# Full scores of the probing attention: rounded, stacked products replaced by plain fp32 products of sixteen rows in four row groups

## The chip, the cores and the metric

The kernel runs on 8 cores of one Trainium2 chip, four batches of the input on each core, with no traffic between cores. The metric is the device time in microseconds (us) of the slowest core.

## The reference

Input x has 32 batches of 375 tokens with 128 channels. A layer of attention with eight heads of sixteen channels comes first. For every head the full score matrix is needed, only to choose the rows that count:

```python
qkv = (x @ qkv_w + qkv_b).reshape(B, N, 3, H, dk)          # H = 8, dk = 16, N = 375
scores = jnp.einsum('bhnd,bhmd->bhnm', q, k) * scale
M = jnp.max(scores, axis=-1) - jnp.mean(scores, axis=-1)
_, top_idx = jax.lax.top_k(M, int(N * 0.25))               # 93 rows of each head
attn = softmax(jnp.where(row_sel[..., None], scores, -1e9), axis=-1)
```

Rows that are not chosen get equal weights. Then follow an output projection, layernorm, a feed-forward block, layernorm, a convolution of width 3, max-pooling by 2, elu and layernorm; a second attention with distance logits; and a mixture of eight experts of which two count per token. The change touches only the computation of `scores` and of their row maxima.

## The kernel before, in words

All engines follow one list, `ORDER`: a word such as `s2` is one step of the stage `s` (scores) for batch 2. Each engine runs the words for which it has work, in this order, and waits on semaphores where data comes from another engine. The stages that matter here are `a` (`project`: queries and keys of a batch), `s` (`scores`), `c` (`choose`: top 93 rows, 12 rounds of eight maxima on VectorE, `c0` for batches 0 and 1, `c1` for 2 and 3), `h` (`rows_of_qv`), `f` (`attention` on the chosen rows), later `k` (rest of the layer), `w` and `m` (experts). The beginning of the list, to the point where the last scores are done, is

```
a0 a0 a0 a0 a0 s0 s0 a0 s0 s0 a0 s0 s0 s0 a1 s0 a1 s0 s0 a1 s0 a1 s0 s1 s1 a1 s1 s1 a1 s1 s1 a1 s1 s1 s1 s1 s1 s1
a2 c0 a2 a2 a2 c0 c0 c0 s2 a2 c0 a2 s2 c0 a2 s2 c0 s2 a3 a3 c0 c0 c0 c0 a3 s2 a3 a3 s2 a3 s2 s2 a3 c0 s2 s2 s2 h0
c0 c0 s2 h0 s3 s3 h1 s3 s3 s3 h1 f0 s3 f0 s3 s3 s3 f0 s3 f0 s3 s3 f1 f0 c1 ...
```

In `project` TensorE turns x (three transposes), multiplies it with the query weights and, with its mean taken off, with the key weights (plain fp32, one product each of 128 rows and 376 columns; lines 446 and 448). ScalarE rounds each result to the high part in the fast format fp32r (lines 776, 778); a product with minus the identity (line 454) leaves the remainder, which is rounded to the low part (781, 783). For each of the four pairs of heads six fp32r products with 0/1 matrices (line 467) lay the parts of sixteen channels one under the other, and ScalarE copies them to `q_stack` and `k_stack` (789, 791), a ring of five pairs. A score tile of 125 rows and 375 columns is then one fp32r product over 128 rows (line 482), in which the stacked parts give the exact sum of all partial products. A batch has 24 tiles. VectorE reduces each tile to its row maxima (line 1093). Batches 0 and 1 use four PSUM banks in turn, so that a tile waits for the reduction of the tile four before it; batches 2 and 3 use banks 2 and 3, and a tile waits for the one two before it. A step of `s` has two tiles. `choose` (1099 to 1109) starts when the 48 tiles of two batches are reduced.

## Time and profile before

| | us |
|---|---|
| time before, median of 3 runs | 358.73 (358.68 to 362.59) |
| profiled execution, span of its slowest core (core 4) | 356.3 |
| median time less that span (the profiled execution's own time is not recorded apart) | 2.4 |
| spans of the 8 cores | 346.5 to 356.3 |
| TensorE busy on core 4 | 291.5 (82%) |
| VectorE busy on core 4 | 246.8 (69%) |
| ScalarE busy on core 4 | 176.5 (50%) |

Times in the rows are microseconds from the start of the span, unless marked ns. PE is TensorE's matrix product, PEld its weight load, DVE VectorE, ACT ScalarE, POOL GpSimd, SP the queue that issues most transfers. PEclk is the granted TensorE clock as a share of full speed. Ends of matrix products are modelled and overlap the next start, so a series is read from start to start. A plain fp32 product appears as two records, an fp32r product as one.

### The profile page before, as it was taken

How to read it: one execution, taken by the hardware profiler on the slowest of the kernel's cores; microseconds unless marked ns; L12 is line 12 of the kernel's file. 1: busy time of each engine (PE TensorE's matmuls, PEld its weight loads, DVE VectorE, ACT ScalarE, POOL GpSimd, SP SyncE). 2: the span in 40 equal slices, each digit the busy share in tenths (PEclk: the TensorE clock that was granted, in tenths of full speed). 3: DMA queues.
4: the chain of work that ended last, by engine and by line, in shares of the span. 5: the costliest groups of instructions: out<-in, count | busy, mean ns of one | idle time of the engine just before them, and what ended most of it. 6: DMA issues, size and time to landing. Idle time of an engine off the chain costs nothing.

```text
span 356.3 us, 4345 instructions; the slowest of 8 cores (346.5 to 356.3 us)
## 1 busy us (share of the span) xinstructions
PE 291.5 (82%) x1376; PEld 229.8 (64%) x1376; DVE 246.8 (69%) x624; ACT 176.5 (50%) x386; POOL 155.5 (44%) x149
## 2 busy tenths in 40 slices
PE   1998887787889978897999767995959956999971
PEld 0677463555559758565967744683939845799950
DVE  4199879888796896786786877278791788226640
ACT  2465345533121525563245355875728751599910
POOL 8200100003650591147367565547364762298830
PEclk9999878989896986999899658899878996699985
DMA  4367000001100000100240001200000000040000
GB/s 109 93 168 238 1 1 0 2 1 47 41 2 0 3 0 5 68 18 0 60 178 0 3 0 76 97 2 0 1 1 2 0 0 2 23 173 2 0 0 22
DMA packets 9732, 12.81 MB, mean 36 GB/s; under 512 B 2048, under 2 KB 6268, under 8 KB 9712
## 3 DMA queue, kind: packets, MB, share of 16 engines
q1 hardware_dynamic: 9712, 12.56, 10.8%
q8 instruction: 11, 0.18, 0.2%
q14 instruction: 9, 0.07, 0.1%
HBM read 12.12 MB, written 0.43 MB: 35 GB/s over the span
## 4 chain that ended last, share of the span: by engine, by line
PE 50%; DVE 29%; issue 9%; ACT 5%; POOL 4%; DMA 1%; POOLq 1%; SPq 0%; ACTq 0%; DVEq 0%
PE ps L718 7%; DVE maxes L1093 5%; PE ps L482 5%; DVE xn L1156 4%; PE ps L467 4%; PE ps L563 4%; PE ps L538 3%; PE ps L703 2%; PE ps L704 2%; PE ps L705 2%; POOL rstd L986 2%; PE ps L576 2%; PE ps L606 2%; DVE choose_rows L1109 2%; DVE top_i L1107 2%
## 5 line engine op out<-in xcount | busy, mean ns | idle before, releaser
L1057 POOL TENSOR_TENSOR moe_hidden_lo<-moe_hidden,moe_hidden_hi 128x752 fp32r<-128x752 f32 x32 | 57.4, 1804 | 26.2 <-ACT moe_hidden L933 26.1
L1093 DVE TENSOR_REDUCE maxes<-ps 125x1 f32<-125x375 f32 x96 | 46.7, 542 | 14.5 <-PE ps L482 13.5
L482 PE MATMUL ps<-k_stack,q_stack 128*125 128x376 f32 x96 | 33.1, 408 | 11.5 <-DVE maxes L1093 8.7
L932 ACT ACTIVATE moe_hidden_hi<-ps,mb 128x376 fp32r<-128x376 f32 x64 | 37.5, 585 | 5.7 <-PE ps L705 5.5
L933 ACT ACTIVATE moe_hidden<-ps,mb 128x376 f32<-128x376 f32 x64 | 37.7, 589 | 0.0
L986 POOL TENSOR_TENSOR rstd<-veps,mhalf 94x2 f32<-94x2 f32 (+1 forms) x20 | 15.4, 768 | 47.8 <-DVE veps L1150 47.6
L1013 POOL TENSOR_SCALAR place<-shape_consts,idx_col 96x376 fp32r<-96x376 f32 x28 | 34.2, 1234 | 0.0
L482 PEld LDWEIGHTS ps<-k_stack,q_stack 128*125 128x125 f32 x96 | 18.0, 197 | 23.6 <-DVE maxes L1093 21.1
L718 PE MATMUL ps<-moe_hidden_hi,mw_lo 128*128 128x376 f32 x64 | 24.0, 374 | 5.1 <-DVE gated L1319 4.7
L995 POOL TENSOR_TENSOR q_lo<-qraw,q_hi 125x384 fp32r<-125x384 f32 x4 | 4.3, 1078 | 53.3 <-ACT q_hi L831 53.3
L703 PE MATMUL ps<-h2n_hi,mw_lo 128*128 128x376 f32 x64 | 25.0, 390 | 0.6 <-ACT gateT L917 0.6
L704 PE MATMUL ps<-h2n_lo,mw_hi 128*128 128x376 f32 x64 | 23.1, 360 | 0.0
L705 PE MATMUL ps<-h2n_hi,mw_hi 128*128 128x376 f32 x64 | 23.0, 359 | 0.0
L718 PE MATMUL ps<-moe_hidden_lo,mw_hi 128*128 128x376 f32 x64 | 23.0, 359 | 0.0
L718 PE MATMUL ps<-moe_hidden_hi,mw_hi 128*128 128x376 f32 x64 | 22.8, 356 | 0.0
L849 ACT ACTIVATE ex<-ps 125x384 f32<-125x384 f32 x24 | 11.4, 489 | 17.2 <-PE ps L551 17.0
L551 PE MATMUL ps<-qsel,kTc 128*125 128x384 f32 x48 | 18.5, 511 | 0.3 <-ACT ex L849 0.3
L1319 DVE TENSOR_TENSOR gated<-ps,gate_bc 128x376 f32<-128x376 f32 x14 | 7.6, 546 | 15.3 <-PE ps L718 15.3
L563 PEld LDWEIGHTS ps<-v,ex 125*96 125x96 f32 x192 | 17.6, 171 | 0.8 <-ACT ex L849 0.5
L1323 DVE TENSOR_TENSOR moeT<-moeT,gated 128x376 f32<-128x376 f32 x14 | 17.7, 1268 | 0.5
L563 PE MATMUL ps<-v,ex 125*96 125x17 f32 x192 | 17.6, 241 | 0.3 <-ACT ex L849 0.3
L467 PE MATMUL ps<-k_part,stacking 128*128 128x376 f32 x64 | 16.3, 381 | 1.3 <-ACT k_stack L791 1.3
(218 smaller groups left out, 718.0 us busy)
## 6 DMA issues: line engine op xcount, KB each, us to landing
mw<-in_W SPq DMA_DIRECT2D x1, 2048.0 KB, 8.3
gate_bc<-gate_scratch SPq DMA_DIRECT2D x2, 752.0 KB, 6.8
idx_bc<-top_idx_scratch SPq DMA_DIRECT2D x4, 375.0 KB
gate_bc<-gate_scratch SPq DMA_DIRECT2D x2, 564.0 KB, 5.5
x<-in_x SPq DMA_DIRECT2D x4, 187.5 KB
shape_consts<-in_consts SPq DMA_DIRECT2D x1, 579.0 KB
w<-in_ffn_w SPq DMA_DIRECT2D x2, 256.0 KB
stacking_loaded<-in_stacking SPq DMA_DIRECT2D x4, 96.0 KB, 2.4
```

The lines of the kernel that those rows point to most:

```text
L467: last = mm(ps[:, bank, 0:NE], sel_r[:, p, 2 * k + part, :], parts[n][part][:], start=(part == 0), stop=(part == 1))
L482: mm(ps[0:TP, score_bank(n), 0:NE], q_stack[:, pair % RING, TP * t:TP * t + TP], k_stack[:, pair % RING, h % 2, :], start=True, stop=True) ...
L563: last = mm(ps[0:S, 7, VW * h:VW * h + VW], ex[0:TP, t, S * h:S * h + S], v[w][0:TP, t, VW * h:VW * h + VW], start=(t == 0), stop=(t == NT ...
L703: mm(bank, mw1_lo[:, e, cols], h2n_hi[g][:], start=True, stop=False)
L704: mm(bank, mw1_hi[:, e, cols], h2n_lo[g][:], start=False, stop=False)
L705: mm(bank, mw1_hi[:, e, cols], h2n_hi[g][:], start=False, stop=True).then_inc(M["hidden"], 1)
L718: last = mm(ps[:, OUTPUT_BANKS[g][e % len(OUTPUT_BANKS[g])], 0:n2], w2_part[:, e, f, :], h_part[e % 2][:, f, :], start=(f == 0 and part == ...
L932: fn(mh_hi[e % 2][:, f, :], bank, ACT.Relu, bias=bias)
L933: fn(mh[e % 2][:, f, :], bank, ACT.Relu, bias=bias).then_inc(M["relu"], 1)
L1013: last = g_.tensor_scalar(place[:, h, :], kc[0:S, K_ROW:K_ROW + NE], idx_col[:, H * b + h:H * b + h + 1], None, ALU.is_equal)
L1057: g_.tensor_tensor(mh_lo[e % 2][:, fs, :], mh[e % 2][:, fs, :], mh_hi[e % 2][:, fs, :].bitcast(F32), ALU.subtract).then_inc(M["low"], 1)
L1093: vv.tensor_reduce(maxes[0:TP, b, i:i + 1], ps[0:TP, score_bank(n), 0:N], AX.X, ALU.max).then_inc(A["maxed"], 1)
```

## The change

`project` makes queries and keys in another layout. The weights of a head are copied by VectorE, once, to 32 columns of which sixteen are zero (`w4`), so one product gives four heads, each in a row group of 32 partitions (`q4`, `k4`, plain fp32). There are two such products for queries and two for keys, and ScalarE copies four results of 375 columns. The rounding, the remainders, the 0/1 matrices, their load and their rounding, and the ring of stacks go. A score tile becomes one plain fp32 product over the sixteen rows of its head at partitions 32j. For batches 0 and 1 a step makes two tiles, of two neighbouring heads in two row groups and two banks; one reduction takes both banks, and a pair waits for the reduction two pairs before. For batches 2 and 3 tiles stay single, in banks 2 and 3. The query bias is laid out by four small loads. `ORDER` is the same; `project` has fewer steps, and the words left over do nothing.

```diff
-        minus_id = sb("minus_id", [128, 128], F32R)
+        w4 = {n: sb(f"w{n}_quads", [128, H, 32]) for n in "qk"}
+        bq4 = sb("bq_quads", [128, QG])
...
-        q_stack, k_stack = passing([("q_stack", [128, RING, NE]), ("k_stack", [128, RING, 2, NE])])
+        q4, k4 = passing([("q_quads", [128, B, QG, NE]), ("k_quads", [128, B, QG, NE])], F32)
...
-            (kc[:], a["consts"]),
+            (kc[:], a["consts"]), (e8[:], a["stacking"]),
...
-            sp.wait_ge(s_sel, 1)
-            for p in range(HP):
-                rows = slice(2 * DK * p, 2 * DK * p + 2 * DK)
-                sp.dma_start(sel_f[rows, NSEL * 128 * p:NSEL * 128 * p + NSEL * 128], a["stacking"]).then_inc(s_sel, 16)
+            sp.wait_ge(s_b4_clear, 1)
+            for j in range(QH):
+                sp.dma_start(bq4[32 * j:32 * j + DK, :],
+                             a["early"][:, P_BQ:P_BQ + 1].rearrange("(g j d) o -> j d (g o)", g=QG, j=QH)[j],
+                             allow_slow_non_contiguous=True).then_inc(s_b4, 16)
...
-                    pe.wait_ge(A["k_stack"], HP * b)
+                    pe.wait_ge(A["k_quads"], b)
                 for t in range(NT):
                     last = tr(ps[:, 4, TP * t:TP * t + TP], x[0:TP, b, t, :], ident[0:TP, 0:TP])
                 last.then_inc(A["x_turned"], 1)
                 yield
-                pe.wait_ge(s_end, 1 + B)
                 pe.wait_ge(A["xT"], b + 1)
                 if b:
-                    pe.wait_ge(A["q_lo"], b)
-                    pe.wait_ge(A["k_lo"], b)
-                mm(ps[:, 5, 0:NE], wqkv[:, 0:C], xT[:, b, :], start=True, stop=True).then_inc(A["q_proj"], 1)
+                    pe.wait_ge(A["q_quads"], b)
+                else:
+                    pe.wait_ge(s_w4, 2)
+                for g, bank in ((0, 5), (1, 6)):
+                    last = mm(ps[:, bank, 0:N], w4["q"][:, QH * g:QH * g + QH, :], xT[:, b, 0:N], start=True, stop=True)
+                last.then_inc(A["q_proj"], 1)
+                yield
                 pe.wait_ge(A["xcT"], b + 1)
-                mm(ps[:, 6, 0:NE], wqkv[:, C:2 * C], xcT[b][:], start=True, stop=True).then_inc(A["k_proj"], 1)
-                yield
-                if b == 0:
-                    pe.wait_ge(s_minus, 1)
-                for n, bank in (("q", 5), ("k", 6)):
-                    pe.wait_ge(A[n + "_hi"], b + 1)
-                    mm(ps[:, bank, 0:NE], minus_id[:], parts[n][0][:], start=False, stop=True,
-                       skip_group_check=True).then_inc(A[n + "_rem"], 1)
-                yield
-
-                if b == 0:
-                    pe.wait_ge(s_sel_ready, 1)
-                for p in range(HP):
-                    for n, banks in (("q", (7,)), ("k", (4, 5))):
-                        if HP * b + p:
-                            pe.wait_ge(A[n + "_stack"], HP * b + p)
-                        pe.wait_ge(A[n + "_lo"], b + 1)
-                        for k, bank in enumerate(banks, start=("q", "k").index(n)):
-                            for part in range(2):
-                                last = mm(ps[:, bank, 0:NE], sel_r[:, p, 2 * k + part, :], parts[n][part][:],
-                                          start=(part == 0), stop=(part == 1))
-                        last.then_inc(A[n + "_pair"], 1)
-                    yield
+                for g, bank in ((0, 7), (1, 4)):
+                    last = mm(ps[:, bank, 0:N], w4["k"][:, QH * g:QH * g + QH, :], xcT[b][:, 0:N], start=True, stop=True)
+                last.then_inc(A["k_proj"], 1)
+                yield
 
             def scores(b):
-                for i in range(TILES):
-                    n = TILES * b + i
-                    back = 4 if b < BG else 2
-                    if n >= back:
-                        pe.wait_ge(A["maxed"], n - back + 1)
-                    h, t = divmod(i, NT)
-                    pair = HP * b + h // 2
-                    pe.wait_ge(A["q_stack"], pair + 1)
-                    pe.wait_ge(A["k_stack"], pair + 1)
-                    mm(ps[0:TP, score_bank(n), 0:NE], q_stack[:, pair % RING, TP * t:TP * t + TP],
-                       k_stack[:, pair % RING, h % 2, :], start=True, stop=True).then_inc(A["scores"], 1)
-                    if i % 2:
-                        yield
+                pe.wait_ge(A["q_quads"], b + 1)
+                pe.wait_ge(A["k_quads"], b + 1)
+                if b >= BG:
+                    for i in range(TILES):
+                        pe.wait_ge(A["maxed"], PAIRS * BG + max(TILES * (b - BG) + i - 1, 0))
+                        g, t, j = i // (QH * NT), i // QH % NT, i % QH
+                        rows = slice(32 * j, 32 * j + DK)
+                        mm(ps[0:TP, 2 + i % 2, 0:N], q4[rows, b, g, TP * t:TP * t + TP], k4[rows, b, g, 0:N],
+                           start=True, stop=True).then_inc(A["scores"], 1)
+                        if i % 2:
+                            yield
+                    return
+                for g in range(QG):
+                    for t in range(NT):
+                        for half in range(2):
+                            n = PAIRS * b + 2 * (NT * g + t) + half
+                            if n >= 2:
+                                pe.wait_ge(A["maxed"], n - 1)
+                            for j in (2 * half, 2 * half + 1):
+                                rows = slice(32 * j, 32 * j + DK)
+                                last = mm(ps[0:TP, j, 0:N], q4[rows, b, g, TP * t:TP * t + TP], k4[rows, b, g, 0:N], start=True, stop=True)
+                            last.then_inc(A["scores"], 1)
+                            yield
 
             def choose(g):
 
-                pe.wait_ge(A["maxed"], TILES * BG * (g + 1))
+                pe.wait_ge(A["maxed"], (PAIRS + TILES * g) * BG)
...
-                    act.wait_ge(A["q_pair"], HP * b)
-                    act.wait_ge(A["k_pair"], HP * b)
                 act.wait_ge(A["q_proj"], b + 1)
-                fn(parts["q"][0][:], ps[:, 5, 0:NE], ACT.Identity, bias=bqT).then_inc(A["q_hi"], 1)
+                if b == 0:
+                    act.wait_ge(s_b4, 16 * QH)
+                for g, bank in ((0, 5), (1, 6)):
+                    last = fn(q4[:, b, g, 0:N], ps[:, bank, 0:N], ACT.Identity, bias=bq4[:, g:g + 1])
+                last.then_inc(A["q_quads"], 1)
+                yield
                 act.wait_ge(A["k_proj"], b + 1)
-                fn(parts["k"][0][:], ps[:, 6, 0:NE], ACT.Copy).then_inc(A["k_hi"], 1)
-                yield
-                act.wait_ge(A["q_rem"], b + 1)
-                fn(parts["q"][1][:], ps[:, 5, 0:NE], ACT.Identity, bias=bqT).then_inc(A["q_lo"], 1)
-                act.wait_ge(A["k_rem"], b + 1)
-                fn(parts["k"][1][:], ps[:, 6, 0:NE], ACT.Copy).then_inc(A["k_lo"], 1)
-                yield
-                for pair in range(HP * b, HP * b + HP):
-                    if pair >= RING:
-                        act.wait_ge(A["scores"], 2 * NT * (pair - RING + 1))
-                    act.wait_ge(A["q_pair"], pair + 1)
-                    fn(q_stack[:, pair % RING, :], ps[:, 7, 0:NE], ACT.Copy).then_inc(A["q_stack"], 1)
-                    act.wait_ge(A["k_pair"], pair + 1)
-                    fn(k_stack[:, pair % RING], ps[:, 4:6, 0:NE], ACT.Copy).then_inc(A["k_stack"], 1)
-                    yield
+                for g, bank in ((0, 7), (1, 4)):
+                    last = fn(k4[:, b, g, 0:N], ps[:, bank, 0:N], ACT.Copy)
+                last.then_inc(A["k_quads"], 1)
+                yield
 
             def part_weights(k):
                 e = k % E
                 if k == 0:
                     act.wait_ge(s_w1, 16)
-                    act.wait_ge(A["scores"], TILES * B)
+                    act.wait_ge(A["scores"], (PAIRS + TILES) * BG)
...
-            g_.memset(xT[:, :, N:NE], 0.0).then_inc(s_end, 1)
-            for u in range(B):
-                g_.memset(xcT[u][:, N:NE], 0.0).then_inc(s_end, 1)
...
-            vv.memset(sel_f[:], 0.0).then_inc(s_sel, 1)
+            vv.memset(bq4[:], 0.0).then_inc(s_b4_clear, 1)
+            for n in "qk":
+                vv.memset(w4[n][:], 0.0).then_inc(s_w4_clear, 1)
             dve.wait_ge(s_w0, 16 * len(early_loads))
-            vv.tensor_scalar(minus_id[:], ident, -1.0, None, ALU.mult).then_inc(s_minus, 1)
-            dve.wait_ge(s_sel, 1 + 16 * HP)
-            vv.tensor_copy(sel_r[:].rearrange("p a b c -> p (a b c)"), sel_f[:]).then_inc(s_sel_ready, 1)
-
+            dve.wait_ge(s_w4_clear, 2)
+            for k, n in enumerate("qk"):
+                vv.tensor_copy(w4[n][:, :, 0:DK], wqkv[:, C * k:C * k + C].rearrange("p (h d) -> p h d", d=DK)).then_inc(s_w4, 1)
             def single(ins):
 
                 cnt[0] += 1
@@ -1087,12 +1056,23 @@
                 dve.wait_ge(T["chain"], cnt[0])
 
             def scores(b):
-                for i in range(TILES):
-                    n = TILES * b + i
+                if b >= BG:
+                    for i in range(TILES):
+                        h, t = QH * (i // (QH * NT)) + i % QH, i // QH % NT
+                        dve.wait_ge(A["scores"], PAIRS * BG + TILES * (b - BG) + i + 1)
+                        vv.tensor_reduce(maxes[0:TP, b, NT * h + t:NT * h + t + 1], ps[0:TP, 2 + i % 2, 0:N], AX.X,
+                                         ALU.max).then_inc(A["maxed"], 1)
+                        if i % 2:
+                            yield
+                    return
+                for i in range(PAIRS):
+                    n = PAIRS * b + i
+                    g, t, half = i // (2 * NT), i // 2 % NT, i % 2
+                    h = QH * g + 2 * half
                     dve.wait_ge(A["scores"], n + 1)
-                    vv.tensor_reduce(maxes[0:TP, b, i:i + 1], ps[0:TP, score_bank(n), 0:N], AX.X, ALU.max).then_inc(A["maxed"], 1)
-                    if i % 2:
-                        yield
+                    vv.tensor_reduce(maxes[0:TP, b, NT * h + t:NT * (h + 2):NT], ps[0:TP, 2 * half:2 * half + 2, 0:N], AX.X,
+                                     ALU.max).then_inc(A["maxed"], 1)
+                    yield
```

## Rows read from the trace of the kernel before

**Rows 1.** The page: busy time of each engine over the span (share, instructions).
```profile
PE 291.5 (82%) x1376; PEld 229.8 (64%) x1376; DVE 246.8 (69%) x624; ACT 176.5 (50%) x386; POOL 155.5 (44%) x149
```

**Rows 2.** Busy time by stage: stretch, its length, each engine's busy time, clock, DMA.
```profile
0.00:17.70 17.70, 9.45 (x23) 6.40 (x24) 5.41 (x3) 6.75 (x14) 10.34 (x36) 1.00 0.37 99
17.70:42.60 24.90, 22.20 (x100) 16.13 (x99) 22.43 (x48) 12.97 (x25) 1.55 (x2) 0.98 0.50 147
42.60:103.40 60.80, 47.43 (x172) 30.72 (x170) 52.32 (x130) 23.94 (x53) 14.27 (x12) 0.87 0.04 14
```

**Rows 3.** Groups, 17.7 to 42.6: count, busy us, mean ns, idle before, releaser.
```profile
L1093 DVE TENSOR_REDUCE maxes<-ps 125x1 f32<-125x375 f32 x48 | 22.4, 540 | 9.0 <-PE ps L482 8.9
...
L467 PE MATMUL ps<-k_part,stacking 128*128 128x376 f32 x24 | 5.2, 340 | 0.0
```

**Rows 4.** The same groups, 42.6 to 103.4.
```profile
L1093 DVE TENSOR_REDUCE maxes<-ps 125x1 f32<-125x375 f32 x48 | 24.2, 543 | 5.5 <-PE ps L482 4.5
L482 PE MATMUL ps<-k_stack,q_stack 128*125 128x376 f32 x48 | 18.5, 430 | 9.9 <-DVE maxes L1093 8.7 <-ACT k_stack L791 1.0
```

**Rows 5.** Timeline of PE at the start: start, length, instruction, count, idle before.
```profile
8.61 1.59 PE L446 MATMUL ps<-xT,early 128*128 128x376 f32 x2 [0.82 <-ACT xT L765]
10.00 1.46 PE L448 MATMUL ps<-xcT,early 128*128 128x376 f32 x2
...
17.21 0.98 PE L482 MATMUL ps<-k_stack,q_stack 128*125 128x376 f32 x3
```

**Rows 6.** Timeline of ACT at the start.
```profile
11.50 0.48 ACT L778 ACTIVATE k_part<-ps 128x376 fp32r<-128x376 f32 x1 [0.68 <-PE ps L448]
11.88 0.57 ACT L781 ACTIVATE q_part<-ps,early 128x376 fp32r<-128x376 f32 x1
```

**Rows 7.** Timeline of DVE, 42.6 to 103: reductions, and one tiny operation.
```profile
49.45 1.00 DVE L1093 TENSOR_REDUCE maxes<-ps 125x1 f32<-125x375 f32 x2 [1.09 <-PE ps L482]
...
53.65 1.00 DVE L1093 TENSOR_REDUCE maxes<-ps 125x1 f32<-125x375 f32 x2 [1.60 <-PE ps L482]
...
66.73 2.08 DVE L1093 TENSOR_REDUCE maxes<-ps 125x1 f32<-125x375 f32 x4
69.47 2.08 DVE L1093 TENSOR_REDUCE maxes<-ps 125x1 f32<-125x375 f32 x4 [0.66 <-PE ps L482]
...
73.18 3.16 DVE L1093 TENSOR_REDUCE maxes<-ps 125x1 f32<-125x375 f32 x6
...
78.31 0.15 DVE L1127 TENSOR_SCALAR lam<-lam 128x1 f32<-128x1 f32 x1
...
80.30 2.08 DVE L1093 TENSOR_REDUCE maxes<-ps 125x1 f32<-125x375 f32 x4 [0.54 <-PE ps L482]
82.86 3.16 DVE L1093 TENSOR_REDUCE maxes<-ps 125x1 f32<-125x375 f32 x6 [0.48 <-PE ps L482]
85.94 1.67 DVE L1170 TENSOR_SCALAR pick<-idx_bc,shape_consts 125x768 fp32r<-125x768 f32 x3
```

**Rows 8.** Timeline of DVE, last reductions of batches 0 and 1.
```profile
34.36 7.38 DVE L1093 TENSOR_REDUCE maxes<-ps 125x1 f32<-125x375 f32 x16 [0.36 <-PE ps L482]
42.64 0.54 DVE L1099 COPY choose_rows<-ps 16x375 f32<-16x375 f32 x1 [0.89 <-PE ps L491]
```

**Rows 9.** Timeline of PE: score tiles two deep, then plain products.
```profile
73.79 0.89 PE L482 MATMUL ps<-k_stack,q_stack 128*125 128x376 f32 x2 [1.46 <-DVE maxes L1093]
74.86 0.89 PE L482 MATMUL ps<-k_stack,q_stack 128*125 128x376 f32 x2 [0.18 <-DVE maxes L1093]
...
81.63 0.81 PE L506 MATMUL ps<-xcT,early 128*128 128x375 f32 x2
```

**Rows 10.** Timeline of PE: products over 128 rows and over 64 rows in turn.
```profile
258.51 0.48 PE L652 MATMUL ps<-ka,qa 128*94 128x188 f32 x2
258.92 0.56 PE L653 MATMUL ps<-kk,ones_f 64*94 64x188 f32 x2
259.41 0.56 PE L652 MATMUL ps<-ka,qa 128*94 128x188 f32 x2
```

More of the change, by code:

```diff
@@ L20 @@
 H, DK = 8, 16
-HP = H // 2
+QG, QH = 2, 4
 TOP = max(1, min(int(N * 0.25), N - 1))
@@ L26 @@
 TILES = H * NT
+PAIRS = TILES // 2
 FF = 512
@@ L42 @@
 SELF_SLOT = S - 1
-NSEL = 6
-RING = 5
 CF, CK = 6, 19
@@ L93, in shape_constants @@
     k[:, K_M + 1] = p != SELF_SLOT
-    k[:, K_E8:K_E8 + E] = np.arange(E)[None]
     return k
 def stacking():
-    channel, row = np.arange(2 * DK)[:, None], np.arange(128)[None]
-    same = (channel // DK == row // (4 * DK)) & (channel % DK == row % DK)
-    copy = row % (4 * DK) // DK
-    blocks = [same & ((copy < 2) == high) for high in (True, False)]
-    for h in range(2):
-        blocks += [same & (row // (4 * DK) == h) & ((copy % 2 == 0) == high) for high in (True, False)]
-    return np.concatenate(blocks, axis=1).astype(np.float32)
+    return np.repeat(np.arange(E, dtype=np.float32)[None], 128, axis=0)
 def audio_tower(nc, a, out):
@@ L173, in audio_tower @@
         xneg = sb("xneg", [128, B])
-        parts = passing([(f"{n}_part{u}", [128, NE]) for n in "qk" for u in range(2)])
-        parts = {n: parts[2 * k:2 * k + 2] for k, n in enumerate("qk")}
         h2nT = [sb(f"h2nT{g}", [128, BG * NP]) for g in range(G)]
         gateT = [sb(f"gateT{g}", [128, BG * NP])[0:E] for g in range(G)]
-        q_stack, k_stack = passing([("q_stack", [128, RING, NE]), ("k_stack", [128, RING, 2, NE])])
+        q4, k4 = passing([("q_quads", [128, B, QG, NE]), ("k_quads", [128, B, QG, NE])], F32)
         mw1_hi = sb("mw1_hi", [128, E, FF], F32R)
         h2n_hi, h2n_lo = ([sb(f"h2n_{n}0", [128, BG * NP], F32R)] for n in ("hi", "lo"))
-        rest_of_stacks = sb("rest_of_stacks", [128, 3 * RING * NE - E * FF - 2 * BG * NP])
+        rest_of_stacks = sb("rest_of_stacks", [128, 2 * B * QG * NE - E * FF - 2 * BG * NP])
         maxes = sb("maxes", [128, B, H * NT])
@@ L195, in audio_tower @@
         vmean = [sb(f"vmean{w}", [S, C]) for w in range(2)]
-        sel_r, = passing([("stacking", [128, HP, NSEL, 128])])
         qraw, q_hi0, q_hi1, q_lo0, q_lo1, idx_bc, r1, *keys, v0, v1, qsel = passing(
@@ L286, in audio_tower @@
         s_set = sem("s_constants_set")
-        s_sel = sem("s_stacking_loaded")
-        s_sel_ready = sem("s_stacking_rounded")
-        s_minus = sem("s_minus_identity")
+        s_w4 = sem("s_weights_laid_by_quads")
+        s_w4_clear = sem("s_quads_of_weights_cleared")
+        s_b4_clear = sem("s_quads_of_biases_cleared")
+        s_b4 = sem("s_query_biases_laid_by_quads")
         s_lam = sem("s_lambda")
@@ L332, in audio_tower @@
         max_flat = max_dram.rearrange("(b h) s -> b (h s)", h=H)
-        def score_bank(n):
-            return n % 4 if n < TILES * BG else 2 + n % 2
         def rest_banks(i):
@@ L1296, in rest @@
                 for t in range(PT_):
-                    vv.tensor_scalar(gateA[w][0:PR, t, :], kc[0:PR, K_E8:K_E8 + E], i8f[w][0:PR, t, 0:1], p12[w][0:PR, t, 0:1],
+                    vv.tensor_scalar(gateA[w][0:PR, t, :], e8[0:PR, :], i8f[w][0:PR, t, 0:1], p12[w][0:PR, t, 0:1],
                                      ALU.is_equal, ALU.mult)
-                    last = vv.tensor_scalar(gateB[w][0:PR, t, :], kc[0:PR, K_E8:K_E8 + E], i8f[w][0:PR, t, 1:2], p12[w][0:PR, t, 1:2],
+                    last = vv.tensor_scalar(gateB[w][0:PR, t, :], e8[0:PR, :], i8f[w][0:PR, t, 1:2], p12[w][0:PR, t, 1:2],
                                             ALU.is_equal, ALU.mult)
```

16 lines of the change are left out of this document (7 added, 9 removed).

## Prediction

> **What bounds the kernel now.** I read the busy times first [rows 1], then the stages [rows 2], then who waits for whom in them. TensorE is busy 82% of the span and VectorE 69%, but these are averages; the change touches only the time up to 103.4, where the last of the 96 score tiles is reduced. The two stretches in which tiles are made belong to VectorE: 22.4 of 24.9 us, and 52.3 of 60.8 us [rows 2]. In the first, nearly all of the 9.0 us of idle time before its reductions is the wait for the first tile, at 17.8, and about 1.5 us is left within the series [rows 3]; 16 reductions in a row take 7.38 us, so one follows another every (7.38 - 0.54)/15 = 0.456 us [rows 8]. In the second its reductions share VectorE with the 12 rounds of `choose`, and idle time before them is 5.5 us [rows 4]. TensorE waits there 8.7 us for reductions [rows 4]: it is the engine with room, and it has it because a tile is one short product.
>
> **The depth of the buffers.** With four banks the reductions run at VectorE's own rate of 0.456. With two (batches 2 and 3) they don't: six take 3.16 us, (3.16 - 0.54)/5 = 0.52 apiece [rows 7], and the pairs of tiles start 74.86 - 73.79 = 1.07 us apart [rows 9]. That is a closed loop: reduction (0.54), release and load of weights, product, drain, next reduction. A product streams 376 columns, 0.157 us at 2.4 GHz, so the loop's fixed part is 1.07 - 0.54 - 0.157 = 0.37 us. This loop decides the change, since it makes the product longer and keeps, or brings in, a depth of two.
>
> **A plain product.** It has two records and takes 0.81 us alone at full clock [rows 9], that is 4 x 0.157 + 0.18 of drain: four streams instead of the one of fp32r. Each record streams 0.314 us; at half clock (1.2 GHz) 0.63, as at the start of the trace, where the two records of L446 are followed by L448 after 1.39 us [rows 5]. That only sixteen rows are used doesn't shorten a stream by any row here; I take 0.314 a record.
>
> **Start, to the first reduction.** Removed: two remainders, twelve stacking products before the first tile and their copies. Added: one more plain product each for queries and keys. Queries start at 8.61 as before [rows 5], four records at half clock are 2.5, four for the keys 2.5, drain 0.2, two key copies of 0.48 [rows 6]: 14.8. The query copies (2 x 0.57, [rows 6]) lie beside the key products. Then a pair in 0.4 + 1.0 to 1.9: first reduction at 16.2 to 17.1, against 17.8. Gain 1.0 us (0.6 to 1.6). The four bias loads stand where four larger ones stood in the SP queue, each behind a memset on VectorE as before, and have until 11 us; if they came late they would hold the first query copy, for which I allow 1 us in the range. The extra load of 4 KB and the cleared weight tiles lie behind the wait for the first transfers and cost nothing.
>
> **Batches 0 and 1 (24.0 us now, 17.7 to 41.7, [rows 8]).** 48 reductions become 24 of two banks. A one-element operation takes 0.15 [rows 7], so 375 elements are 0.54 - 0.15 = 0.39, and a pair 0.15 + 0.78 = 0.93 (no more than twice 0.54; 768 elements took 1.67/3 = 0.56 in a copy-like operation [rows 7], the lower bound). A pair of tiles has four records. If a record may run beside one in another row group but starts come in order, the second record of the first tile runs beside the first of the second: three streams, 0.94. Two pairs then cost 0.37 + 0.94 + 0.93 = 2.24 us, 1.12 a pair, and the series 0.93 + 23 x 1.12 = 26.7. Into it falls the projection of batch 1: transposes 0.3, queries and keys 1.26 each, together 2.8, of which the slack of 1.12 - 0.94 at three places takes 0.5: +2.3. Before, buffers four deep hid this. Changing between products over 128 and over 64 rows costs something: two records of 188 columns are 0.31 of streams, but groups start 0.41 and 0.49 apart [rows 10], so up to 0.18 a change, six changes, 1.1. Sum 30.1, or +6.1 us. The stacking products that go here (24 of one kind are 5.2 us of busy time [rows 3]) were hidden behind VectorE and return little.
>
> By the Trainium skill ("TensorEngine Tiling (Array Packing)", Key Properties) a change of tiling mode drains TensorE, a change of tile does not; the trace agrees as far as the 0.18 us goes. By it the 387 us below, with a drain at each change of group, would not come about.
>
> **Batches 2 and 3 (60.8 us).** Tiles stay single and two deep. Where a round of `choose` stands between steps (1.7 us), two products of 0.63 are hidden. Where steps follow each other, every refill of two tiles costs 4 x 0.157 - 0.157 = 0.47 more. In VectorE's order the runs have 8, 6, 12, 6 and 6 tiles, which are 3 + 2 + 5 + 2 + 2 = 14 refills: +6.6. In the run of 12 TensorE also does the rows of q and v, which now leave VectorE idle only 0.54 and 0.48 [rows 7]; without room that is about 1.0 more, and changes of mode 0.5. To the good: the idle 1.60 before the reduction at 53.65 and most of the 0.66 at 69.47 [rows 7] were stacking and go, -2.1; the first tile of batch 2 comes 0.3 later. Sum +6.3.
>
> **The rest.** ScalarE loses 32 stack copies and stays far from the bound [rows 1]. VectorE's rounding of the 0/1 matrices and GpSimd's clearing of the extra columns go too, ahead of any tile and beside TensorE's first products. The order after 103 is unchanged, so I pass the shift on whole. Sum: -1.0 + 6.1 + 6.3 = +11.4. The profiled execution has 356.3 of span and the median 2.4 more: 356.3 + 2.4 + 11.4 = 370.1, so 370.
>
> **Rivals.**
> Full overlap: all records of a pair's two tiles run side by side, 0.63 us. A pair then costs (0.37 + 0.63 + 0.93)/2 = 0.97, the series 23.2, inserts 1.8, changes 1.1: 26.1, +2.1. The second stretch doesn't gain, since a tile there waits for a bank: total +7.4, 366. For it: separate rows, separate banks. Against: records in order within a tile. Chance 0.20.
> The Trainium skill ("TensorE: Matmul & The Clock Gate", Part 3) says that products in different row groups run together, four of them 3.07 times as fast as in series, which points to this rival; no row here shows two row groups at once.
> No overlap: the row groups do nothing for time. Four streams 1.26, (0.37 + 1.26 + 0.93)/2 = 1.28 a pair, 30.4 + 2.8 + 1.1 = 34.3, +10.3; total +15.6, 374. With a drain of 0.18 at each change of group too, TensorE needs 1.62 a pair (+18) and 14 refills get 5 more: 387. For it: the trace shows products only one after another. Chance 0.23.
> Half clock: TensorE is granted only 1.2 GHz through these stretches, the level that its records show at the start [rows 5]. A pair is (0.37 + 1.88 + 0.93)/2 = 1.59, first stretch about +20, second 14 x 1.1 = +15: 393. Against: the clock of these stretches is 0.98 and 0.87 now [rows 2], and TensorE would be no less busy in them. Chance 0.06.
> Faster: the short products cost little, and VectorE alone sets the time. Its pair follows every 0.456 + 0.39 = 0.85: 0.93 + 23 x 0.85 = 20.5, -3.5; the 5.5 us of idle time of the second stretch [rows 4] go, and 1.0 at the start: 349. It decides only if a pair's four records stream in 2 x 0.85 - 0.93 - 0.37 = 0.40 us, little more than one record. Chance 0.08.
>
> **How the numbers follow.** My forecast has 0.40, with 366 to 374 for itself (a pair reduction of 0.73 to 1.08, and the inserts hidden or not); other causes 0.03. The range should leave out half clock and the fast case and reach into the drains: 358 to 384. A measurement of this kernel can tell about 2%, 7.2 us: under 351.6 is faster (0.09), up to 365.9 is the same (0.27: half of the full overlap, the low end of my case), above is slower (0.64).
>
> **What would show it.** Right: in batches 0 and 1 reductions of 750 elements about 0.93 long and 1.1 apart, with idle gaps before each that end with a score product; starts of a pair's four records 0.31 apart in three slots (two: full overlap; four: none). In runs of batches 2 and 3 pairs of tiles 1.5 apart instead of 1.07; first reduction near 17; the choosing rounds begin about 5 us later. Wrong: reductions back to back, records of a sixteen-row product shorter than 0.31, or starts 0.63 apart (half clock); or a shift that is lost again after 103.

## The result, and the profile after

The changed kernel takes 392.87 us (median of 4 runs, 390.44 to 393.48) against 358.71 (355.77 to 362.59). The ratio is 1.0935, 95% interval 1.0889 to 1.0982: slower by 34 us. The forecast was slower, 370, range 358 to 384. The direction was right and the time is outside the range. Some executions of a kernel fall in a slower state, in which the cores of one die show a lower clock; the ratios here compare executions outside it, single medians include them, and where no ratio is given a kernel is best read by its stretches below.

Busy time by stage on the slowest core of the changed kernel (core 5, span 391.7), with the columns of [rows 2]. The stretches run from the start to the first reduction of a score tile, to the copy that opens the first `choose`, to the copy that opens the second, and to the end:

```profile
0.00:14.31 14.31, 7.16 (x19) 3.36 (x19) 0.97 (x6) 4.74 (x10) 8.63 (x31) 1.00 0.22 60
14.31:50.95 36.64, 33.52 (x106) 13.29 (x107) 22.08 (x24) 4.21 (x12) 1.52 (x2) 0.56 0.42 113
50.95:134.81 83.86, 74.29 (x176) 36.87 (x175) 52.12 (x132) 14.58 (x38) 13.91 (x12) 0.58 0.03 10
134.81:391.70 256.89, 215.98 (x1085) 179.90 (x1085) 165.49 (x442) 132.79 (x296) 129.49 (x99) 0.84 0.09 26
```

The two stretches of scores were 24.9 and 61.7 us on the slowest core before; they are 36.6 and 83.9. VectorE is busy as long as before in each (22.1 against 22.4, and 52.1 against 53.3), so all of the growth is waiting. The column before the last two is the granted clock: 0.56 and 0.58, where it was 0.98 and 0.87 [rows 2]. TensorE is busier than before and has little more than half the clock.

The groups of instructions of the two kinds of tiles over the whole span (busy, mean ns, idle time before and who ended it), to be read against [rows 3] and [rows 4]:

```profile
L450 PE MATMUL ps<-k_quads,q_quads 16*125 16x375 f32 x96 | 42.5, 819 | 8.9 <-DVE maxes L1063 7.9
L1063 DVE TENSOR_REDUCE maxes<-ps 125x1 f32<-125x375 f32 x48 | 24.5, 544 | 26.2 <-PE ps L450 25.8
L1073 DVE TENSOR_REDUCE maxes<-ps 125x2 f32<-125x750 f32 x24 | 22.1, 939 | 22.3 <-PE ps L463 22.3
L463 PE MATMUL ps<-k_quads,q_quads 16*125 16x375 f32 x96 | 26.6, 829 | 4.0 <-DVE maxes L1073 2.4
```

The pair reduction takes 939 ns, as forecast (0.93). Idle time before reductions went from 9.0 to 22.3 and from 5.5 to 26.2 us, ended by score products in both. How long a stream is shows in TensorE's timeline:

```profile
22.71 1.62 PE L463 MATMUL ps<-k_quads,q_quads 16*125 16x375 f32 x4
24.26 2.87 PE L433 MATMUL ps<-xT,wq_quads 128*128 128x375 f32 x4
27.06 1.63 PE L463 MATMUL ps<-k_quads,q_quads 16*125 16x375 f32 x8
```

The middle row is the projection of queries, full height, four records in 2.87 us: four streams of 0.63, twice the 0.314 of full clock, and 0.36 beside them. The first row is a pair of score tiles, also four records, in 1.62 us: two streams of 0.63 and the same 0.36, not three and not four. So the two row groups do run side by side, record by record, and at 1.2 GHz. The third row has eight records, the four tiles of two pairs in four row groups, in 1.63 us: where banks are free all four run side by side. VectorE's timeline shows what follows for pairs, and in its last three rows for single tiles:

```profile
37.57 1.86 DVE L1073 TENSOR_REDUCE maxes<-ps 125x2 f32<-125x750 f32 x2 [0.80 <-PE ps L463]
40.23 1.86 DVE L1073 TENSOR_REDUCE maxes<-ps 125x2 f32<-125x750 f32 x2 [0.80 <-PE ps L463]
42.89 1.85 DVE L1073 TENSOR_REDUCE maxes<-ps 125x2 f32<-125x750 f32 x2 [0.80 <-PE ps L463]
...
74.08 0.55 DVE L1063 TENSOR_REDUCE maxes<-ps 125x1 f32<-125x375 f32 x1 [0.67 <-PE ps L450]
74.98 0.55 DVE L1063 TENSOR_REDUCE maxes<-ps 125x1 f32<-125x375 f32 x1 [0.35 <-PE ps L450]
76.33 0.55 DVE L1063 TENSOR_REDUCE maxes<-ps 125x1 f32<-125x375 f32 x1 [0.80 <-PE ps L450]
```

Two pairs every 2.66 us, 1.33 a pair; two single tiles every 76.33 - 74.08 = 2.25 us, where [rows 9] had 1.07. With full overlap at half clock the prediction's loop gives (0.37 + 1.26 + 0.93)/2 = 1.28, and for single tiles 0.37 + 0.54 + 1.25 = 2.16.

The same core shows the same pairs at both levels of the clock. Its rows for three parts of the first stretch, and VectorE's timeline across the middle one:

```profile
16.00:32.00 16.00, 16.00 (x47) 6.34 (x47) 7.52 (x9) 2.87 (x8) 0.00 (x0) 0.50 0.68 177
33.00:36.00 3.00, 1.67 (x10) 0.64 (x10) 2.76 (x4) 0.00 (x0) 0.00 (x0) 1.00 0.77 214
37.00:50.00 13.00, 12.40 (x41) 4.79 (x39) 9.23 (x10) 0.07 (x1) 1.52 (x2) 0.50 0.00 1
```

```profile
32.97 1.78 DVE L1073 TENSOR_REDUCE maxes<-ps 125x2 f32<-125x750 f32 x2 [2.46 <-PE ps L463]
34.99 1.79 DVE L1073 TENSOR_REDUCE maxes<-ps 125x2 f32<-125x750 f32 x2 [0.24 <-PE ps L463]
```

At a granted clock of 1.00 the next two reductions start 34.99 - 32.97 = 2.02 us after the first two, at 0.50 it is 2.66: in one kernel the clock alone makes this difference. And TensorE was busy for 16.00 of 16.00 us in a part that had 0.50.

### The profile page after: what moved, and what is told of

It is laid out like the page before. It is cut to its first block, busy times and chain, and to the rows that moved or that the text cites. A ratio compares the mean times of both kernels' runs of the same rounds, so it can differ in the third digit from the quotient of the medians.

```text
span 391.7 us, 4164 instructions; the slowest of 8 cores (381.2 to 391.7 us)
## 1 busy us (share of the span) xinstructions
PE 330.9 (84%) x1384; PEld 233.4 (60%) x1384; DVE 240.7 (61%) x602; ACT 156.3 (40%) x354; POOL 153.6 (39%) x144
## 4 chain that ended last, share of the span: by engine, by line
PE 51%; DVE 29%; issue 8%; POOL 4%; DMA 3%; ACT 2%; POOLq 0%; SPq 0%; ACTq 0%; DVEq 0%
PE ps L450 8%; PE ps L698 6%; PE ps L463 5%; PE ps L543 4%; DVE xn L1136 4%; DVE top_i L1087 3%; PE ps L518 3%; DVE choose_rows L1089 3%; DVE top_v L1085 3%; DVE maxes L1063 2%; PE ps L683 2%; POOL rstd L954 2%; PE ps L531 2%; DVE maxes L1073 2%; PE ps L684 2%
## 5 line engine op out<-in xcount | busy, mean ns | idle before, releaser
L450 PE MATMUL ps<-k_quads,q_quads 16*125 16x375 f32 x96 | 42.5, 819 | 8.9 <-DVE maxes L1063 7.9
L1063 DVE TENSOR_REDUCE maxes<-ps 125x1 f32<-125x375 f32 x48 | 24.5, 544 | 26.2 <-PE ps L450 25.8
L1073 DVE TENSOR_REDUCE maxes<-ps 125x2 f32<-125x750 f32 x24 | 22.1, 939 | 22.3 <-PE ps L463 22.3
L954 POOL TENSOR_TENSOR rstd<-veps,mhalf 94x2 f32<-94x2 f32 (+1 forms) x20 | 15.3, 767 | 51.6 <-DVE veps L1130 51.4
L450 PEld LDWEIGHTS ps<-k_quads,q_quads 16*125 16x125 f32 x96 | 17.2, 276 | 28.9 <-DVE maxes L1063 23.2
L463 PE MATMUL ps<-k_quads,q_quads 16*125 16x375 f32 x96 | 26.6, 829 | 4.0 <-DVE maxes L1073 2.4
L683 PE MATMUL ps<-h2n_hi,mw_lo 128*128 128x376 f32 x64 | 24.9, 390 | 0.6 <-ACT gateT L888 0.6
L820 ACT ACTIVATE ex<-ps 125x384 f32<-125x384 f32 x24 | 11.5, 489 | 26.4 <-PE ps L531 26.1
L531 PE MATMUL ps<-qsel,kTc 128*125 128x384 f32 x48 | 22.0, 590 | 0.0
L543 PEld LDWEIGHTS ps<-v,ex 125*96 125x96 f32 x192 | 21.0, 198 | 1.1 <-issue 0.6
L463 PEld LDWEIGHTS ps<-k_quads,q_quads 16*125 16x125 f32 x96 | 9.6, 276 | 19.9 <-DVE maxes L1073 14.3
L543 PE MATMUL ps<-v,ex 125*96 125x17 f32 x192 | 21.0, 261 | 0.0
```

What stands on the lines that cost most here:

```text
L450: mm(ps[0:TP, 2 + i % 2, 0:N], q4[rows, b, g, TP * t:TP * t + TP], k4[rows, b, g, 0:N], start=True, stop=True).then_inc(A["scores"], 1)
L463: last = mm(ps[0:TP, j, 0:N], q4[rows, b, g, TP * t:TP * t + TP], k4[rows, b, g, 0:N], start=True, stop=True)
L543: last = mm(ps[0:S, 7, VW * h:VW * h + VW], ex[0:TP, t, S * h:S * h + S], v[w][0:TP, t, VW * h:VW * h + VW], start=(t == 0), stop=(t == NT ...
L683: mm(bank, mw1_lo[:, e, cols], h2n_hi[g][:], start=True, stop=False)
L1063: vv.tensor_reduce(maxes[0:TP, b, NT * h + t:NT * h + t + 1], ps[0:TP, 2 + i % 2, 0:N], AX.X, ALU.max).then_inc(A["maxed"], 1)
L1073: vv.tensor_reduce(maxes[0:TP, b, NT * h + t:NT * (h + 2):NT], ps[0:TP, 2 * half:2 * half + 2, 0:N], AX.X, ALU.max).then_inc(A["maxed"], 1)
```

## The experiments

All runs are compared by the two stretches of scores. In the table each number is the median over the eight cores of the profiled execution (the last column: of the times of all executions); "to first" ends with the first reduction, "0, 1" is the stretch of batches 0 and 1, "2, 3" of batches 2 and 3, clock is the granted clock in these two.

| kernel | to first | 0, 1 | 2, 3 | rest | clock in both | time, us |
|---|---|---|---|---|---|---|
| before | 15.1 | 24.7 | 59.4 | 250.3 | 0.99, 0.91 | 358.7 |
| changed (16 rows) | 13.8 | 36.1 | 81.6 | 253.9 | 0.58, 0.58 | 392.9 |
| rows32 | 14.3 | 33.9 | 78.0 | 255.4 | 0.63, 0.64 | 390.7 |
| rows64 | 14.2 | 26.4 | 67.4 | 257.5 | 1.00, 0.82 | 373.9 |
| rows128 | 14.8 | 33.8 | 66.2 | 254.0 | 1.00, 0.95 | 376.0 |
| same_group | 14.5 | 51.1 | 87.1 | 254.6 | 0.54, 0.60 | 420.0 |
| filler | 14.3 | 52.1 | 82.0 | 255.8 | 0.58, 0.64 | 414.8 |
| filler_long | 14.4 | 52.4 | 77.4 | 251.2 | 0.77, 0.78 | 422.3 |
| one_pass16 | 13.8 | 25.7 | 63.8 | 252.5 | 0.60, 0.65 | 365.2 |
| before_two_deep | 15.3 | 32.0 | 60.8 | 252.6 | 0.95, 0.91 | 367.4 |
| before_rows64 | 15.0 | 26.5 | 67.1 | 253.4 | 0.80, 0.68 | 371.7 |
| before_plain | 16.0 | 39.0 | 66.9 | 254.1 | 1.00, 1.00 | 382.3 |
| masked64 | 17.9 | 29.1 | 71.4 | 255.2 | 1.00, 0.83 | 383.0 |

The kernel before had medians of 359.4, 360.0 and 361.2 beside the three groups of runs: rows32, rows128, same_group and filler; rows64, one_pass16, before_two_deep and before_rows64; before_plain, masked64 and filler_long. In filler the first stretch takes 50 to 58 us, depending on the core.

**The rows of a product.** Three kernels with one edit, in both places where a tile is made:

```diff
-rows = slice(32 * j, 32 * j + DK)
+rows = slice(32 * j, 32 * j + 32)            # rows32
+rows = slice(64 * (j % 2), 64 * (j % 2) + 64)  # rows64
+rows = slice(0, 128)                         # rows128
```

> The changed kernel, with each score product taken over all 32 rows of its row group instead of 16; the other sixteen hold zeros, so the result is the same. Theory (the clock): the changed kernel is slow because TensorE is granted 1.2 GHz in most of 14 to 135 us, while the overlap of two row groups works. If 32 rows don't alter the granted clock, the time stays at 393 us. If the clock rises with the rows, it falls towards 366. Rival (the mode): the products are slow because they are row-group products, whatever the clock; then 393 and the clock says nothing.

> The changed kernel, with each score product over 64 rows (the scores of two heads summed, which alters the computation), the two tiles of a pair in the two halves of the array. It stands between 32 rows (granted clock 0.63 in the stretches of scores) and 128 rows (1.00 and 0.95) and keeps two products side by side. Theory: the clock depends on the rows that the score products use and comes back here, and the two halves run side by side at full clock; a pair then follows every 0.97 us, batches 0 and 1 take about 27 us instead of 36.6, the single tiles as with 128 rows, and the kernel takes 366 to 371 us. Rival: the overlap exists only at half clock, or not between halves: 376 us, as with 128 rows. If the clock stays low, 385 us or more.

> The changed kernel, with each score product over all 128 rows, so that each tile holds the sum of the scores of four heads (the computation is altered in this, and nothing else is). Count, columns and passes of the products are the same, but no two can run side by side. Theory (the clock): full-height products bring the clock back to 2.4 GHz; a pair then costs (0.37 + 1.26 + 0.93)/2 = 1.28 us, a refill of two single tiles 1.54, and the kernel takes about 374 to 378 us, less than the changed kernel although the overlap is lost. Rival (plain fp32 alone is the cost, the clock stays at 1.2 GHz): pairs need 2.51 us of stream, 24 of them 60 us, and the kernel takes 415 us or more.

Measured 390.7, 373.9 and 376.0 us. With 128 rows the count, the columns and the passes of the products are those of the changed kernel, no two can overlap, and yet the kernel is 17 us faster. The stretches of its slowest core and of that of rows64:

```profile
14.79:48.55 33.76, 33.05 (x110) 18.25 (x109) 22.58 (x25) 4.40 (x12) 1.52 (x2) 1.00 0.47 121
48.55:115.13 66.58, 54.19 (x178) 29.11 (x176) 53.32 (x131) 14.32 (x38) 14.28 (x12) 0.95 0.05 12
```

```profile
14.57:41.00 26.43, 23.51 (x110) 9.19 (x107) 21.55 (x25) 4.25 (x12) 0.50 (x1) 1.00 0.57 157
41.00:106.75 65.75, 54.00 (x176) 26.63 (x174) 52.24 (x131) 14.24 (x38) 15.12 (x14) 0.84 0.04 12
```

The clock is back at 1.00 in batches 0 and 1 in both, and since rows64 still works in row groups, it is not row groups as such that cost the time. At full clock the forecast's prices can be checked alone. VectorE's timelines, rows128 first, then rows64:

```profile
36.79 0.94 DVE L1073 TENSOR_REDUCE maxes<-ps 125x2 f32<-125x750 f32 x1 [0.32 <-PE ps L463]
38.08 0.94 DVE L1073 TENSOR_REDUCE maxes<-ps 125x2 f32<-125x750 f32 x1 [0.35 <-PE ps L463]
39.35 0.94 DVE L1073 TENSOR_REDUCE maxes<-ps 125x2 f32<-125x750 f32 x1 [0.32 <-PE ps L463]
```

```profile
34.74 5.67 DVE L1073 TENSOR_REDUCE maxes<-ps 125x2 f32<-125x750 f32 x6 [0.15 <-PE ps L463]
```

Without overlap a pair follows every (39.35 - 36.79)/2 = 1.28 us, the number worked out for that case; with two halves side by side every (5.67 - 0.94)/5 = 0.95 (worked out: 0.97). So the loop was priced rightly at full clock, and the overlap is whole. rows64 is above the 366 to 371 us expected: in batches 2 and 3 it had a clock of 0.82, not that of rows128, and no shorter stretch. Sixteen rows of zeros more (rows32) raise the clock only from 0.58 to 0.63 and 0.64, and save 5.8 us in the two stretches; in the time as a whole the 2.2 us between the kernels can't be told from nothing.

**No overlap at the low clock.**

```diff
-rows = slice(32 * j, 32 * j + DK)
+rows = slice(32 * (j // 2 * 2), 32 * (j // 2 * 2) + DK)
```

> The changed kernel, with both tiles of a pair (and neighbouring single tiles) in one row group, so that the scores of four heads are computed twice and those of four not at all. Theory (two row groups run side by side, record by record): the two tiles of a pair now stream one after the other, 2.51 instead of 1.26 us at half clock, a pair costs (0.4 + 2.5 + 0.93)/2 = 1.9 instead of 1.33 us, 24 of them +14 us, and the single tiles some us more: 407 to 412 us. Rival (no overlap in the changed kernel, pair times come from elsewhere): 393 us, unchanged.

Measured 420.0 us; batches 0 and 1 take 51.1 instead of 36.1. Pairs come two in 3.89 us (46.25 to 50.14), 1.95 each, the number expected:

```profile
46.25 0.94 DVE L1073 TENSOR_REDUCE maxes<-ps 125x2 f32<-125x750 f32 x1 [1.40 <-PE ps L463]
47.80 0.94 DVE L1073 TENSOR_REDUCE maxes<-ps 125x2 f32<-125x750 f32 x1 [0.60 <-PE ps L463]
50.14 0.94 DVE L1073 TENSOR_REDUCE maxes<-ps 125x2 f32<-125x750 f32 x1 [1.41 <-PE ps L463]
```

That is the overlap's worth within the changed kernel: 15 us in the first stretch, 5 to 6 in the second, 20 to 21 by the medians of the cores. I had put the total at 407 to 412 and it is 8 us more. Most of these stand on the cores that end last. The second stretch of the slowest core (core 6) was

```profile
65.19:159.37 94.18, 91.26 (x176) 44.48 (x175) 53.44 (x131) 14.57 (x38) 13.98 (x12) 0.54 0.03 9
```

94.2 us at a clock of 0.54, as on core 0, where most cores had 87.1 at 0.60; on the slowest core of the changed kernel it was 83.9. So on the slowest cores the stretches grew by 14.5 and 10.3 us.

**Adding work to raise the clock.** After nearly every step of scores a product that nobody reads:

```diff
+def fill():
+    mm(ps[:, 7, 0:FILL], ident, wqkv[:, 0:FILL], start=True, stop=True)   # FILL = 128, or 375
```

> The changed kernel with 44 more products: behind nearly every step of scores a plain fp32 product of 128 rows and 128 columns into a bank that nobody reads at the time (its result is not used). Theory (the clock): the extra work raises the granted clock between 14 and 135 us; a pair costs 1.0 to 1.25 us instead of 1.33, a refill of two tiles 1.5 to 1.9 instead of 2.25, and the kernel gets faster by adding work, 370 to 382 us. Rival (the mode or the passes are the cost, the clock follows only): each filler adds 0.2 to 0.8 us with its two changes of mode, 395 to 410 us.

> The run with fillers again, each filler of 375 columns instead of 128 (plain fp32, 128 rows, result unused). Theory (the clock follows what the whole stretch of TensorE's work looks like, and full-height work of this length lifts it): granted clock near 1.0 in the two stretches, a pair with its filler needs 0.63 + 0.63 + 0.36 = 1.6 us, batches 0 and 1 about 42 us, less than with the short filler (52) though three times as much was added; 395 to 410 us in all. Rival (the clock stays low whatever stands between sixteen-row products): fillers of 1.25 us each, 24 pairs of 3.1 us, 75 us for batches 0 and 1 and 450 us or more in all.

Measured 414.8 (ratio 1.163, 1.150 to 1.176) and 422.3. With 128 columns the clock stayed at 0.58 in batches 0 and 1 and rose only to 0.64 in 2 and 3, and the kernel lost 22 us, more than the rival's 395 to 410 allowed: my expectation that adding work makes it faster was wrong. With 375 columns batches 0 and 1 took 52.4 us, no more than with 128, at a clock of 0.77, and batches 2 and 3 took 77.4 instead of 82.0. So longer full-height products did lift the clock, at a price above the gain. The 422.3 is the time of a single core in each of the two executions: in the profiled one core 0 took 421.8 us and the others 394 to 400. The first stretch of core 0, and that of core 5 of the same execution:

```profile
14.60:87.20 72.60, 71.44 (x154) 25.16 (x154) 22.49 (x25) 3.85 (x11) 1.52 (x2) 0.54 0.21 57
```

```profile
14.30:66.70 52.40, 51.12 (x153) 18.95 (x152) 22.49 (x25) 3.75 (x10) 1.53 (x2) 0.77 0.29 79
```

Same instructions, 20 us apart, by the clock that was granted. Core 0's 72.6 is near the 75 of the rival; the 52.4 of six other cores (the eighth has 57.1, at 0.70) lies between the rival and my 42.

**Passes.** Left out here are the low parts of queries and keys, and the last key of each row (in the products, as shown, and in the reductions):

```diff
-q4, k4 = passing([("q_quads", ...), ("k_quads", ...)], F32)
+q4, k4 = passing([("q_quads", ...), ("k_quads", ...)])          # rounded to fp32r
-mm(ps[0:TP, j, 0:N], q4[rows, b, g, TP * t:TP * t + TP], k4[rows, b, g, 0:N], ...)
+mm(ps[0:TP, j, 0:N - 1], q4[rows, b, g, TP * t:TP * t + TP], k4[rows, b, g, 0:N - 1], ...)
```

> The changed kernel with queries and keys rounded once to fp32r and one score product of one pass over sixteen rows (left out: the low parts, and the last key of each row). It asks what the four passes cost beside the clock. Theory (the time is passes times clock in a loop two deep): even at 1.2 GHz a pair streams only 0.31 us, (0.4 + 0.31 + 0.93)/2 = 0.82 is below VectorE's 0.85, batches 0 and 1 take about 23 to 25 us, and the kernel 352 to 360 us, with a granted clock as low as in the changed kernel. Rival (a low clock alone costs the time, in the projections and the rows of q and v too): 370 us or more.

Measured 365.2 us (three runs of 360.3 to 370.3, so it can't be told from the kernel before), between the 352 to 360 expected and the rival's 370. The clock is as low as in the changed kernel, but a stream of 0.31 us fits into the loop: six pair reductions in a row take 5.20 us, (5.20 - 0.94)/5 = 0.85, VectorE's own rate.

```profile
32.49 5.20 DVE L1073 TENSOR_REDUCE maxes<-ps 125x2 f32<-125x748 f32 x6
```

So in batches 0 and 1 the low clock costs little without the four passes: 25.7 us against 24.7. In batches 2 and 3 the rival has a part: with one pass at 0.65 they still take 63.8 us, 4.4 more than before. The same passes in the kernel before, four banks deep, full height, stacking kept:

```diff
-q_stack, k_stack = passing([("q_stack", [128, RING, NE]), ("k_stack", [128, RING, 2, NE])])
+q_stack, k_stack = passing([("q_stack", [128, RING, NE]), ("k_stack", [128, RING, 2, NE])], F32)
```

> The kernel before, with its stacks kept in plain fp32, so that a score product has four passes over 128 rows instead of one; banks, depth and stacking stay. It prices the passes at full clock without the shallower buffers. Theory (passes load TensorE, the clock stays full): TensorE needs 24 x 0.63 + 24 x 0.16 + 3 = 22 us a batch, so batches 0 and 1 take about 40 us instead of 24.8 and batches 2 and 3 about 68 to 72 instead of 59: 380 to 386 us. Rival (four banks hide the longer products): 362 us.

Measured 382.3 us (ratio 1.067, 1.060 to 1.074), with 39.0 us in the first stretch, near the 40 expected, and 66.9 in the second, a little less. TensorE is the bound of the first, busy 38.6 of 39.0 us at a clock of 1.00:

```profile
16.74:55.69 38.95, 38.63 (x146) 25.54 (x145) 26.34 (x48) 11.81 (x23) 1.54 (x2) 1.00 0.35 103
```

**Depth.**

```diff
-return n % 4 if n < TILES * BG else 2 + n % 2
+return 2 + n % 2
-back = 4 if b < BG else 2
+back = 2
```

> The kernel before, with its tiles of batches 0 and 1 in two banks instead of four; nothing else is altered. It prices the depth of the buffers alone, with short products. Theory: reductions follow every 0.52 us instead of 0.456, 48 of them +3 us, and the projection of batch 1 is no longer hidden, +1 to 2 us: 362 to 364 us. Rival (depth doesn't matter while products are short): 359 us.

Measured 367.4 us, ratio 1.0245 (1.0168 to 1.0322). The price is twice what I had worked out: batches 0 and 1 take 32.0 instead of 24.7. The loop (0.52 a tile) gives 3 of the 7; the rest are stacking products that stand between the tiles in TensorE's order. They show as idle time before every few reductions; TensorE's rows of the same time follow:

```profile
33.68 1.00 DVE L1093 TENSOR_REDUCE maxes<-ps 125x1 f32<-125x375 f32 x2 [0.65 <-PE ps L482]
34.90 1.00 DVE L1093 TENSOR_REDUCE maxes<-ps 125x1 f32<-125x375 f32 x2 [0.21 <-PE ps L482]
36.41 2.08 DVE L1093 TENSOR_REDUCE maxes<-ps 125x1 f32<-125x375 f32 x4 [0.51 <-PE ps L482]
```

```profile
34.45 0.73 PE L482 MATMUL ps<-k_stack,q_stack 128*125 128x376 f32 x2 [0.64 <-ACT k_stack L791]
35.02 0.50 PE L467 MATMUL ps<-q_part,stacking 128*128 128x376 f32 x2
35.36 0.84 PE L467 MATMUL ps<-k_part,stacking 128*128 128x376 f32 x4
36.04 0.51 PE L482 MATMUL ps<-k_stack,q_stack 128*125 128x376 f32 x2
```

**Two attempts at something better.** The first takes the row groups into the kernel before:

```diff
-    mm(..., q_stack[:, pair % RING, TP * t:TP * t + TP], k_stack[:, pair % RING, h % 2, :], ...)
+    rows = slice(64 * (h % 2), 64 * (h % 2) + 64)
+    mm(..., q_stack[rows, pair % RING, TP * t:TP * t + TP], k_stack[rows, pair % RING, :], ...)
```

> The kernel before, with row groups used for the stacked products instead: a score tile is one fp32r product over the 64 rows that hold the four parts of its head, so that one stack of keys per pair of heads does for both; per pair four stacking products instead of six, and a key copy of 376 columns instead of 752. The computation is the same. Theory (idle time of VectorE by stacking goes, clock stays): 1.0 us at the start and about 2 us in batch 2 and 3, 355 to 357 us. Rival (64 rows lower the clock and the two-deep loop gets longer): 360 to 366 us.

Measured 371.7 us, ratio 1.0298 (1.0198 to 1.0399): slower, although it has a third fewer stacking products and shorter copies. The rival held, and more than it said: the clock fell to 0.80 and 0.68, and batches 2 and 3 take 67.1 us instead of 59.4, with score products of one pass. Its slowest core had 0.52 in the second stretch, which then took 73.3 us:

```profile
42.75:116.01 73.26, 66.42 (x156) 39.00 (x155) 50.74 (x131) 22.00 (x53) 14.00 (x12) 0.52 0.03 11
```

The second mends the change with products over 64 rows, in which zeros stand for the other head:

```diff
-w4 = {n: sb(f"w{n}_quads", [128, H, 32]) for n in "qk"}
+w4 = {n: sb(f"w{n}_quads", [128, H, 32]) for n in ("q0", "q1", "k")}   # q0: even heads, q1: odd heads
-for j in (2 * half, 2 * half + 1):
-    rows = slice(32 * j, 32 * j + DK)
-    last = mm(ps[0:TP, j, 0:N], q4[rows, b, g, TP * t:TP * t + TP], k4[rows, b, g, 0:N], ...)
+for j in (half, half + 2):
+    rows = slice(64 * (j // 2), 64 * (j // 2) + 64)
+    last = mm(ps[0:TP, 2 * half + j // 2, 0:N], q4[rows, half, b % 2, g, TP * t:TP * t + TP], k4[rows, b, g, 0:N], ...)
```

> The change mended: the same computation as the reference, with a score product over 64 rows. Queries are laid out twice, once with the odd and once with the even heads of each group as zeros, so a product over the 64 rows of two heads gives the scores of one; the two tiles of a pair lie in the two halves. It costs two more plain products and two more copies a batch than the changed kernel. Theory (with 64 rows the clock stays high and two halves run side by side, as in the run with 64 rows): 371 to 374 us of that run and about 2 to 4 more for the projections, 373 to 378 us, 15 us or more below the changed kernel and above the kernel before. Rival (zeros or the added waits bring the low clock back): 390 us or more.

Measured 383.0 us, 10 us below the changed kernel, with the clock as in rows64 (1.00, 0.83). It is 9 us above rows64, where I allowed 2 to 4. The second layout of the queries was priced too low: it delays the first tile by 3.7 us and lengthens the stretches by 2.7 and 4.0. Its two products use the banks of the first two and wait for their copies:

```profile
7.43 2.87 PE L436 MATMUL ps<-xT,wq_quads 128*128 128x375 f32 x4 [0.73 <-ACT xT L749]
11.49 2.87 PE L436 MATMUL ps<-xT,wq_quads 128*128 128x375 f32 x4 [1.19 <-ACT q_quads L763]
```

No kernel here is faster than the one before.

## Why the prediction was wrong, step by step

**Start.** Forecast -1.0 us, measured 15.1 to 13.8 as medians over the cores, -1.3. The gain was right. The first reduction came at 14.3 on the slowest core and not near 17, because the forecast was tied to core 4, which starts its queries late: at 8.61 [rows 5], where core 5 of the changed kernel starts them at 6.97.

**A pair reduction.** Forecast 0.93, measured 0.94. Right.

**A plain product.** "I take 0.314 a record" is the step that failed. At the low clock a record streams 0.63 us, and the low clock holds through nearly all of both stretches (granted 0.56 and 0.58). I had this as the rival "half clock", with 393 us, and gave it 0.06. The argument against it was that the stretches had 0.98 and 0.87 before and that TensorE would be no less busy. TensorE is indeed busier (33.5 of 36.6 us, and 16.00 of 16.00 in the part shown above), and the clock fell all the same: how busy TensorE was said nothing of the clock that sixteen-row products got. There was no row in the trace with a stretch of such products, so the clock was an unknown and should have carried more weight, and the range should have reached 393. Why the clock falls with such products stays open; the runs show that it goes with the rows of a product, and not with these alone.

**What it cost.** Clock apart, the pair and the single tiles behave as in rows64 (first stretch) and rows128 (second). From 36.1 to 26.4 is 9.7 us, from 81.6 to 66.2 is 15.4: about 25 of the 34 us are the clock's. These are differences between profiled executions of kernels that differ in rows alone; in the second stretch rows128 also has no overlap, and its clock is 0.95 where before it was 0.91, so 15.4 is only near the clock's share.

**Batches 0 and 1.** Forecast +6.1 with three streams for four records. The records of the two tiles overlap wholly: two streams. At full clock the stretch is 26.4 us, 1.7 more than before, where the rival "full overlap" had 2.1 more and my own case 6.1. So this term was too high in my forecast for the clock that I assumed, and its mechanism (records in order, one slot lost) was wrong. The rival's reason, different rows and different banks, was right. The Trainium skill ("TensorE: Matmul & The Clock Gate", Part 3) has products in different row groups run together; the 0.95 us a pair and the same_group run agree with it.

**Batches 2 and 3.** Forecast +6.3. At a clock of 0.95 (rows128) the stretch is 6.8 us longer than before; at 0.58 it is 22.2 longer. Fourteen refills at 2.25 - 1.07 = 1.18 us are 16.5 of these; the rest I put down to the projections and the rows of q and v, which run at half clock too, without a run that shows it apart. The mechanism was right, the size near for full clock.

**The rest.** Forecast 0. After the second `choose` opens, the medians of the cores are 250.3 and 253.9, with clocks of 0.85 and 0.84. Other kernels whose instructions there are the same have 251 to 258, so 3.6 us is within what this part varies.

**The rivals' sum.** Half clock had 393, which is the measured time, but not by its parts: it had +20 and +15 for the stretches where +11.4 and +22.2 were measured. That the sum came out right is luck. Three slots instead of two made the first too long, and the second left out part of what runs at half clock.

**Depth of two.** It was named as what decides the change. Two deep alone costs the kernel before about 9 us by the ratio of before_two_deep, but at full clock the first stretch of the changed layout is only 1.7 us longer (rows64), and no stacking stands between its tiles. Depth matters as long as the loop is longer than VectorE's own rate: at half clock with four passes it is 1.33 against 0.85, and with one pass (one_pass16, 25.7 us) it hardly matters.

## What to carry to other kernels

When a change makes products smaller in height, its price has to be worked out at both clock levels, and the low one needs a real chance unless a stretch of such products stands in the trace; that TensorE will be busy is no argument. A series of products of known length (a projection that stands between them) is a quick reading of the clock: here 0.63 us a record instead of 0.314. And a longer product costs little until the closed loop of product, reduction and release through the banks gets longer than the reducing engine's own rate (or, as in before_plain, TensorE's own work does), so work out both first.
